# Attention layers of a graph network: rows spread over the partitions by three bf16 products in place of one fp32 product

**Profile.** The page is one execution under the profiler, slowest core; times in us unless marked ns, Lnnn a source line. Parts: engine busy times, 40 slices in busy tenths (PEclk is TensorE's granted clock), DMA queues, the critical chain, the costliest instruction groups (busy, mean ns, idle before and its releaser), DMA issues. The chain is left out here.

```text
span 2176.4 us, 36583 instructions
## 1 busy us (share of the span) xinstructions
PE 1706.6 (78%) x9771; PEld 850.5 (39%) x9772; DVE 1495.9 (69%) x4029; ACT 1128.7 (52%) x2234; POOL 905.4 (42%) x833
## 2 busy tenths in 40 slices
PE   2777776882778887888888888679978997999676
PEld 0222222551334443434444444454535543553344
DVE  7999997334556666666666656568877887888554
ACT  6777776112333334433333333358867885888311
POOL 1000000005666666666666666126544553555300
PEclk9999999886898999999999999779999998999877
DMA  6000000102111111111111111400000000000000
GB/s 174 0 0 0 0 0 14 59 8 58 31 32 30 30 34 32 30 30 31 31 31 34 30 30 26 111 6 1 1 1 1 1 1 1 1 1 1 15 1 15
DMA packets 29631, 50.72 MB, mean 23 GB/s; under 512 B 12820, under 2 KB 13826, under 8 KB 29054
## 3 DMA queue, kind: packets, MB, share of 16 engines
q1 hardware_dynamic: 11890, 31.59, 4.6%
q0 software_dynamic: 17664, 18.12, 4.3%
HBM read 36.58 MB, written 7.39 MB: 20 GB/s over the span
## 5 line engine op out<-in xcount | busy, mean ns | idle before, releaser
L809 POOL DMA_INDIRECT adj<-h_table,l_idx x544 | 556.7, 1023 | 300.0 <-issue 152.3
L999 DVE TENSOR_SCALAR adj<-adj,node_key 125x1024 f16<-125x1024 f16 x825 | 372.5, 495 | 335.7 <-PE psum L944 147.5
L944 PE MATMUL psum<-adj,x_sb 125*128 125x512 f16 x1650 | 441.9, 409 | 141.7 <-DVE adj L999 122.6
L1557 POOL TENSOR_TENSOR gat_ring<-gat_ring,adj 125x750 f32<-125x750 f32 (+2 forms) x225 | 311.8, 1387 | 272.7 <-ACT gat_ring L1611 270.8
L1452 DVE SCALAR_TENSOR_TENSOR gat_ring<-x_sb,gat_node,psum 125x750 f32<-125x750 f32 (+2 forms) x375 | 317.9, 861 | 64.4 <-PE psum L1688 26.3
L872 ACT ACTIVATE l_z<-psum 128x320 f32<-128x320 f32 x204 | 88.9, 436 | 451.9 <-remote 208.8
L944 PEld LDWEIGHTS psum<-adj,x_sb 125*128 125x128 f16 x1650 | 160.7, 103 | 361.6 <-DVE adj L999 170.8
L387 PE MATMUL psum<-col_hot,src_hot 128*128 128x500 bf16 x808 | 204.9, 375 | 109.6 <-DVE src_hot L316 90.0
L1685 PE MATMUL psum<-gat_ring,gat_hx 125*65 125x500 f32 (+1 forms) x500 | 245.6, 581 | 21.4 <-POOL gat_ring L1557 11.3
L313 DVE TENSOR_SCALAR col_hot<-iota_h,c_tab 128x500 bf16<-128x500 f16 x808 | 227.8, 347 | 24.6 <-PE psum L387 19.9
L1608 ACT ACTIVATE gat_ring<-gat_ring,gat_node 125x750 f32<-125x750 f32 (+2 forms) x225 | 182.3, 810 | 62.4 <-DVE gat_ring L1452 60.6
(11 more groups left out here) (241 smaller groups left out, 2144.6 us busy)
## 6 DMA issues: line engine op xcount, KB each, us to landing
adj<-h_table,l_idx POOLq DMA_INDIRECT x544
adj<-key_table SPq DMA_DIRECT2D x33, 250.0 KB
adj<-adj SPq DMA_DIRECT2D x3, 1662.5 KB
adj_saved<-adj SPq DMA_DIRECT2D x1, 3840.3 KB
adj<-adj_saved SPq DMA_DIRECT2D x5, 688.2 KB
x_sb<-in_x SPq DMA_DIRECT2D x1, 781.2 KB
x_saved<-x_sb SPq DMA_DIRECT2D x1, 781.2 KB
out<-x_sb SPq DMA_DIRECT2D x5, 156.2 KB
```

What stands on the lines that cost most here:

```text
L809: pool.indirect_dma_start(out=to[:, t, :], out_offset=None, in_=table[:, :], in_offset=bass.IndirectOffsetOnAxis(ap=index[:, t:t + 1], axi ...
L944: last = pe.matmul(psum[:, PAIR[half] + t, :], h_parts[:, k, :], select[0:P, k % SELECTS, t * GE:(t + 1) * GE], start=(k == 0), stop=(k == ...
L999: v.tensor_scalar(select[0:P, k % SELECTS, :], keys, node_key[:, k:k + 1], None, ALU.is_equal).then_inc(s_sel, 1)
L1557: pool.tensor_tensor(slot, slot, adj[:, k, cols(c)], ALU.mult).then_inc(s["weight_ready"], 1)
```

**Timings so far.**

| | before |
|---|---|
| profiled execution | 2178.6 us |
| its span | 2176.4 us |
| TensorE busy, whole span | 1706.6 us, 78% |
| VectorE busy, whole span | 1495.9 us, 69% |
| granted TensorE clock, share of full speed | 0.923 |

**Task.**

```python
def gat(x, src, dst, W, a_src, a_dst, b):
    h = x @ W
    alpha_s = h @ a_src
    alpha_d = h @ a_dst
    e = leaky_relu(alpha_s[src] + alpha_d[dst], 0.2)
    m = segment_max(e, dst)
    ex = exp(e - m[dst])
    alpha = ex / (segment_sum(ex, dst) + 1e-16)
    return segment_sum(alpha[:, None] * h[src], dst) + b
# three times, with relu between the layers
```

**Change tried.** The shifts `rr` are split on VectorE into three bf16 parts: five more node steps per chunk round to bf16, subtract, round, subtract and round. Each part is broadcast as the weights of a product with a 16-bit identity, and three products add up in PSUM for each tile and row. Row 2 waits for 11 node steps in place of 6, and inside a layer the five new steps stand after the next exponent (and a mask, where VectorE has one there).

```diff
--- before.py
+++ after.py
@@ -1104,10 +1104,12 @@
             starts_i = sb("gat_window_starts_i", [P, WINDOWS], I32, scope)
             starts = sb("gat_window_starts", [P, WINDOWS], FP32, scope)
             rr = sb("gat_shifts", [P, 2, NT], FP32, scope)
+            rr_parts = sb("gat_shift_parts", [P, 3, 2, NT], BF16, scope)
+            ident16_p = ident16[0:P, 0:P]
             ext = sb("gat_ext", [P, 8], FP32, scope)
             attention(nc, sem, dict(
                 inv_deg=inv_deg, adj=adj, psum=psum, ident=ident, x_sb=x_sb, x_flat=x_flat, aggT=aggT, vecs=vecs, deg=deg, stat=stat, ring=ring,
-                hT=hT, asd=asd, node=node, rr=rr, ext=ext, wx=wx, levels=levels, starts_i=starts_i, starts=starts, adj_all=adj_all, over_features=over_features, feats=(hx, o_all),
+                hT=hT, asd=asd, node=node, rr=rr, rr_parts=rr_parts, ident16=ident16_p, ext=ext, wx=wx, levels=levels, starts_i=starts_i, starts=starts, adj_all=adj_all, over_features=over_features, feats=(hx, o_all),
                 x_saved=x_saved, adj_saved=adj_saved, vecs_in=vecs_in[:, 2 * D:],
                 x_kept=free[0:P, 0:2 * NT * D].bitcast(FP32).rearrange("p (t d) -> p t d", d=D),
                 w=lambda layer: mat(f"G_W{layer + 1}"), w_all=mats[0:D, MATS.index("G_W1"):MATS.index("G_W3") + 1, :],
@@ -1237,6 +1239,7 @@
     adj, psum, ident, x_sb, x_flat, aggT, vecs, deg, stat, ring, hT, asd, node, rr, ext, wx = (b[k] for k in (
         "adj", "psum", "ident", "x_sb", "x_flat", "aggT", "vecs", "deg", "stat", "ring", "hT", "asd", "node", "rr", "ext", "wx"))
     levels, starts_i, starts = b["levels"], b["starts_i"], b["starts"]
+    rr_parts, ident16 = b["rr_parts"], b["ident16"]
     codes = levels[:, :, 0:WINDOWS].bitcast(mybir.dt.int16)
     over_features = b["over_features"]
     a_unit, k_s, bits, m_log, neg_a_s, rsum, a_base = (node[:, k, :] for k in range(7))
@@ -1252,6 +1255,7 @@
     ROW1 = 6
     PROJECT_AT, ABSORB_AT, SUMMED_AT, NODE_AT = 6, 11, 17, 20
     MASK_LAG = 2
+    NODE_STEPS = 11
     WXC = D + 3
 
     row_parts = (slice(0, EVEN), slice(EVEN, P))
@@ -1424,7 +1428,7 @@
                 if i == 0:
                     dve.wait_ge(s["levels_summed"], g + 1)
                 if g > 0 or i > 0:
-                    dve.wait_ge(s["node_rows"], 6 * g + i)
+                    dve.wait_ge(s["node_rows"], NODE_STEPS * g + i)
                 if i == 0:
                     op = v.tensor_scalar(mine, level_sums_of(g)[:, :, 0:WINDOWS].bitcast(I32), LOW_CODE, HIGH_CODE, ALU.max, ALU.min)
                 elif i == 1:
@@ -1435,8 +1439,12 @@
                     op = v.scalar_tensor_tensor(log, r2, 0.2, r2, ALU.mult, ALU.max)
                 elif i == 4:
                     op = v.tensor_tensor(r1, ad, log, ALU.subtract)
-                else:
+                elif i == 5:
                     op = v.scalar_tensor_tensor(r2, ad, 0.2, log, ALU.mult, ALU.subtract)
+                elif i % 2 == 0:
+                    op = v.tensor_copy(rr_parts[:, i // 2 - 3, :, tiles], rr[:, :, tiles])
+                elif i < 10:
+                    op = v.tensor_tensor(rr[:, :, tiles], rr[:, :, tiles], rr_parts[:, i // 2 - 3, :, tiles], ALU.subtract)
                 op.then_inc(s["node_rows"], 1)
                 if i == 0 and g < GC:
                     degrees_in(g)
@@ -1503,7 +1511,7 @@
                 shifts(layer, link)
                 if layer == 0:
                     dve.wait_ge(s["x_kept"], 32)
-                for i in range(6):
+                for i in range(NODE_STEPS):
                     node_step(first, i)
                 for c in range(GC):
                     g = first + c
@@ -1514,7 +1522,7 @@
                         if c > 0 and ABSORB_AT <= k < ABSORB_AT + ops:
                             absorb(g - 1, k - ABSORB_AT)
                         if c + 1 < GC:
-                            for i in {NODE_AT - 1: (0,), NODE_AT: (1, 2), NODE_AT + 1: (3, 4, 5)}.get(k, ()):
+                            for i in {NODE_AT - 1: (0,), NODE_AT: (1, 2), NODE_AT + 1: (3, 4, 5), NODE_AT + 2: (6, 7, 8, 9, 10)}.get(k, ()):
                                 node_step(g + 1, i)
                 for n in range((first + GC) * NT - MASK_LAG, (first + GC) * NT):
                     mask(n)
@@ -1646,7 +1654,7 @@
                 if i == 0:
                     pe.wait_ge(s["levels_ready"], g // GC + 1)
                     if g >= 2:
-                        pe.wait_ge(s["node_rows"], 6 * (g - 1))
+                        pe.wait_ge(s["node_rows"], NODE_STEPS * (g - 1))
                     if 2 <= g < GC + 2:
                         pe.wait_ge(s["degrees_read"], min(g - 1, GC))
                 at = (GSTART[c] + t) * P
@@ -1658,12 +1666,13 @@
             def row(r, bank, c, done):
                 for t in range(GCHUNK[c]):
                     at = GSTART[c] + t
-                    last = pe.matmul(pair(bank)[:, t, 0:P], rr[:, r, at:at + 1].to_broadcast([P, P]),
-                                     ident[0:P, 0:P], start=True, stop=True)
+                    for part in range(3):
+                        last = pe.matmul(pair(bank, 128)[:, t, 0:P], rr_parts[:, part, r, at:at + 1].to_broadcast([P, 128]),
+                                         ident16, start=(part == 0), stop=(part == 2))
                 last.then_inc(done, 1)
 
             def row2(g):
-                pe.wait_ge(s["node_rows"], 6 * (g + 1))
+                pe.wait_ge(s["node_rows"], NODE_STEPS * (g + 1))
                 row(1, sums_of(g), g % GC, s["row2_in_psum"])
 
             def row1(g):
```

**Effect.** Change in run time: +0.52%.

The kernel with the change takes 2198.19 us (median of 14 runs, 2191.66 to 2203.97), beside 2185.84 us for the kernel before (14 runs, 2173.95 to 2194.26). The ratio is 1.0052, 95% interval 1.0034 to 1.0070: slower by about 11 us (the two medians differ by 12.4). The profiled execution has a span of 2189.3 us (before 2176.4) at a granted clock of 0.919 (before 0.923).

What follows compares the result with a forecast made beforehand. TensorE was taken to set the pace between 1440 and 2010 us. Twelve chunk changes at 1.25 us net gave 15 us, three layer starts 2 us, about +17 us in sum; the forecast was 2203 us, range 2186 to 2219.

Steps and rivals of the forecast that it cites:

- The rows: TensorE's row products over 150 tiles: three one-pass products save at most 14 us, or 9 us by weight loads.
- The later start of row 2: At 12 chunk changes row 2 starts 2.75 us later; slack hides about 0.35, leaving 2.4 us.
- a mask in two of five cases: Before the new VectorE steps a 0.9 us mask sometimes comes, counted as 0.4 us of row 2's later start.
- a meeting with GpSimd: A new VectorE step that meets GpSimd's product waits for its end, counted as 0.4 us per chunk change.
- The other two terms of 0.4 us: In row 2's later start: 0.4 us for a VectorE mask and 0.4 us for waiting on GpSimd's product.
- What comes back: Per chunk change, 0.55 us from row 1's vanished wait for the last exponent and 0.6 from two faster rows.
- The step that failed: Between 1440 and 2010 us TensorE sets the pace, so time it idles there is mostly lost for good.
- The net 1.25 us per change: At each chunk change, what remains of 2.4 us after the gains; 15 us for twelve.
- the forecast of 2 us in all: At the three layer starts, node steps in the open add 1.0 us less 0.3 each: 2 us.
- The strongest way to the other side: TensorE's queued products and VectorE's slack hide nearly all the later start, saving 9 us: 2181 us; chance of faster 0.05.

**Why the prediction was right.**

**The direction and the size.** Forecast was 2203 us (2186 to 2219), +15 us on the runs it was made from, though its terms came to +17; measured 2198.19, ratio 1.0052 (1.0034 to 1.0070), about +11 us. The forecast of "slower" meant more than 0.5%, and the interval lies on both sides of that. Each chunk of target nodes opens with two product rows on TensorE, row 2 and then row 1, which spread the chunk's shifts over the partitions. From them VectorE forms 25 exponents, 0 to 24, and the next chunk's row 1 waits for the last. The main cause is that the five new VectorE steps, 0.90 us, stand in VectorE's line of work at each chunk change, which ends at row 1. At the second layer's change to its third chunk that line, from the reading of the level sums to the end of exponent 24, takes 1697.09 to 1706.05 = 8.96 us before and 1701.05 to 1710.91 = 9.86 us after. Its first and last instruction, for before and then for after; after has also the first new step, at 1707.26, and the exponent behind the last, at 1708.16:

```profile
1697.09 0.55 DVE L1429 TENSOR_SCALAR x_sb<-psum 125x378 f32<-125x378 int32 x1 [1.82 <-PE psum L1653]
...
1705.06 0.99 DVE L1452 SCALAR_TENSOR_TENSOR gat_ring<-x_sb,gat_node,psum 125x750 f32<-125x750 f32 x1
```

```profile
1701.05 0.55 DVE L1433 TENSOR_SCALAR x_sb<-psum 125x378 f32<-125x378 int32 x1 [1.82 <-PE psum L1661]
...
1707.26 0.17 DVE L1445 CAST gat_shift_parts<-gat_shifts 125x12 bf16<-125x12 f32 x1
...
1708.16 0.99 DVE L1460 SCALAR_TENSOR_TENSOR gat_ring<-x_sb,gat_node,psum 125x750 f32<-125x750 f32 x1
...
1709.92 0.99 DVE L1460 SCALAR_TENSOR_TENSOR gat_ring<-x_sb,gat_node,psum 125x750 f32<-125x750 f32 x1
```

With the steps alone, the fp32 products kept and nothing waiting for the steps, the kernel took 1.0054 of the time before (1.0038 to 1.0069), +0.9 us per chunk change in the second layer. The faster products give 0.40 us of it back per change: with them alone the ratio was 0.9962 (0.9947 to 0.9976).

**The rows: nearly right.** The prediction gave 9 to 14 us of TensorE time for three one-pass products in place of one fp32 product; the group fell from 39.6 to 32.5 us, 7.1, a little under, and the kernel with the products alone was 8.4 us faster. 18 weight loads took 0.99 us, 55 ns each, near the 57 ns taken from the level sums. The Trainium skill, FP8 and Floating Point Precision, TensorE Precision Notes, has a true fp32 product pass the array four times. Three one-pass products are then three quarters of it: 1.38 us would become 1.04, an estimate from that page, and the trace has 0.99.

**The later start of row 2: the sign right, the size too large.** The prediction let row 2 start 2.75 us later, 2.4 after slack, from the five steps, an exponent, a mask in two of five cases and a meeting with GpSimd. Measured at the first layer's change to its third chunk were 1.90 us of wait where there had been none: the steps 0.90 and the exponent 0.90. Over all twelve changes the wait grew by 1.6 us on average. The other two terms of 0.4 us are zero. A chunk has 25 source tiles and VectorE masks by the number modulo 5, so no mask of VectorE falls between the old steps and the new ones in any chunk. And all 75 steps took 165 to 175 ns, none held up by GpSimd.

**What comes back: near.** 0.55 us a change was forecast for the wait of row 1 for the last exponent; it fell from 6.9 to 1.2 us, 0.48 each over twelve. 0.6 us was forecast for two faster rows of mixed width; a pair of six-tile rows gives 0.78.

**The step that failed: which line carries the cost.** The prediction said that TensorE, the busiest engine, loses what it idles, and charged the change with the wait for row 2. That wait did grow, from 7.4 to 30.0 us, but at the chunk changes it isn't the price. With the steps put ahead of the exponent it was 8.2 us shorter and the chunk changes were no faster (41.67 us from one row 1 to the next, against 41.55). With both rows one product later it was 15 us shorter and the kernel was slower still, 1.0099, since row 1 came later and TensorE ran out of products in the next chunk. That the sum came out near is in part luck: TensorE's line and VectorE's line end at row 1 within 0.2 us of each other there, so that charging either gives nearly the same, which the prediction had not worked out. The net 1.25 us per change that was forecast is 0.49 us measured. At the three layer starts, where TensorE has no other product to do, the wait is the price, and there the forecast of 2 us in all was too small: TensorE's wait before the first row 2 grew by 1.0 us in each layer, 3 us in all. In the first layer that row starts 8.91 us after the start of the level codes, where it was 7.88. With the fp32 products kept, the kernel that waits for all steps took 48.39 us from the last row 1 of the first layer to the first row 2 of the second, and the one that doesn't wait 47.50 (ahead of the third layer 49.18 and 49.12, but at unequal clocks, 0.88 and 0.85).

**Where the 11 us lie.** In the two traces eight of the nine changes between rows 1 of one layer take 0.47 to 0.50 us more each. The ninth, the last of the third layer, takes 1.11 more (42.77 against 41.66): TensorE stood 2.92 us before its row 2, whose 12 weight loads then took 1.18 us where they take 0.66 at the full clock. Together these are 5.0 us. In the second layer, at the same granted clocks as before (0.89 and 0.88), it is 48.34 us against 47.39 from the last row 1 of the layer ahead to the first row 2, and 29.21 against 28.17 from there to row 1 of the second chunk. Taken for every layer, as an estimate, these are 3 times 1.0 and 3 times 1.0 us. Together some 11 us, as measured. The other layers had more than that in these traces: 49.48 against 47.42 us ahead of the third layer, and from the first row 2 to row 1 of the second chunk 30.97 against 29.05 in the first (clock 0.85 against 0.88) and 30.64 against 28.08 in the third (0.83 against 0.88). From the first row 2 to the last row 1 the two traces differ by 13.6 us, over the whole span by 12.9. Nor do the parts add up in whole times: the steps alone cost 11.9 us and the products alone gave 8.4, which leaves 3.5 of the 11. No run here separates the clock from the wait at the layer starts.

**The strongest way to the other side didn't come.** It was that queued products and VectorE's slack hide the later start. VectorE has no slack at a chunk change: between the level sums and exponent 24 it doesn't pause in the second layer's change to its third chunk, and TensorE's queue can't hide it since the next chunk can't begin before row 1.

**What to carry to other kernels.**

Time saved on the busiest engine and time added to another one aren't to be set against each other by busy time: look for the point at which the next stage opens (here row 1) and count what each line of work that ends there gains or loses. A large wait just ahead of that point, such as the 30.0 us for the steps, may for the most part be the shadow of a second line that ends at the same time; shorten the wait alone and see whether the period from one opening to the next moves. And before a product is traded for smaller ones, price the preparation of its operands on the engine that makes them: 0.90 us of steps bought two rows that were 0.39 us shorter each, only one of them on the way.

**What the runs showed of the hardware.**

**Operations that meet on VectorE and GpSimd.** In the kernel with both rows one product later, a mask of VectorE (two inputs in SBUF, 125x750) took 2.31 us, from 1534.45 to 1536.76, where a GpSimd product (1534.35 to 1535.97) was under way when it began. Another, from 1529.88 to 1530.81, had begun before GpSimd's product and took 0.93 us; there the GpSimd product took 2.24 us, where 1.51 is its shortest shown here. In both, the one that began second was the one that took longer. The two GpSimd products:

```profile
1503.98 1.51 POOL L1565 TENSOR_TENSOR gat_ring<-gat_ring,adj 125x750 f32<-125x750 f32 x1 [1.34 <-ACT gat_ring L1619]
...
1530.05 2.24 POOL L1565 TENSOR_TENSOR gat_ring<-gat_ring,adj 125x750 f32<-125x750 f32 x1 [3.23 <-ACT gat_ring L1619]
```

The Trainium skill, SBUF — State Buffer, Who interferes with whom, says that a VectorE operation with both inputs in SBUF contends with the reads of GpSimd. The trace agrees. The new steps escaped it: in the first layer's change to its third chunk GpSimd stood 3.2 us for ScalarE while they ran.

**The clock after a pause.** In the kernel with both rows one product later TensorE stood 1.88 us, and the pair of products behind it took 1.22 us in place of 1.03. By stretch in that kernel, the columns are the stretch, its us, busy us (and records) of TensorE, its weight loads, VectorE, ScalarE and GpSimd, then the granted clock, DMA share and GB/s:

```profile
1490.12:1532.32 42.20, 38.25 (x292) 19.90 (x289) 35.75 (x51) 34.60 (x43) 23.88 (x15) 1.00 0.00 1
...
1536.00:1541.00 5.00, 4.18 (x13) 1.78 (x14) 4.42 (x5) 3.61 (x5) 2.23 (x2) 0.66 0.02 3
1541.00:1575.00 34.00, 32.66 (x222) 16.46 (x220) 28.03 (x43) 26.20 (x32) 18.96 (x12) 1.00 0.00 1
```

The engine was at its full 2.4 GHz before, part of the time at 1.2 GHz behind the pause (0.66 on average over 5 us), and at full speed again after 1541. That chunk took 45.95 us from row 1 to row 1 (1532.32 to 1578.27), against 43.16 in the full change with the rows in their old place and 42.66 before. TensorE's listed waits in it came to 3.9 us, against 2.8 in the full change. So 1.1 us more of waiting went with 2.8 us more of time, and 5 us at 0.66 leave out 1.7 us (an estimate). No run separates the clock from the pauses.
